# The second group norm's statistics as sums on ScalarE, none on VectorE, and new orders of the engines

### What is the reference?

```python
def reference(x, ...):                  # x: (8, 128, 16, 16) fp32
    x = conv_ref(x, bias, up, down)     # + bias, x2 upsample (12-tap FIR), leaky relu, downsample
    x_norm = group_norm(x, gn1, 32)     # 32 groups of 4 channels, over 16 x 16 pixels
    q, k, v = qkv_w @ x_norm + qkv_b    # 8 heads of 16, 256 positions
    a = softmax(q.T @ k / 4) @ v
    a = out_w @ a + out_b
    a = group_norm(a, gn2, 32)          # mean and variance of each group of 4 channels x 256 positions
    h, g = split(mlp1_w @ a)            # 512 each
    return x + mlp2_w @ (silu(h) * g)
```

### What does the change do?

`read_proj` lets ACT add up `attn` along the row while it writes it (`accum_out`), and a new ACT call, `square_attn(i)`, squares `attn` and adds up the squares. The two sums go where mean and mean of squares went; `read_means` scales by 1/256 in the copy that it makes anyway. `statistics` and `means` are gone from DVE, with `stat6` and two semaphores. `group_means` waits for the squares of the batch's last image. The lists of all five engines are written anew, from the middle of the front on; no matmul is added or removed.

```diff
@@ SP
-            rows(6)
             store(0)
             store(1)
+            rows(6)
+            store(2)
             rows(7)
...
@@ POOL
-            normalise(4)
+            for j in range(4, 7):
+                normalise(j)
             merge(0)
-            for j in range(5, 8):
-                normalise(j)
+            normalise(7)
...
@@ ACT
-                act.activation(dst, po[:, 0, 0:N], ACT.Identity, bias=out_bias[:, :]).then_inc(attn_ready, 1)
+                act.activation(dst, po[:, 0, 0:N], ACT.Identity, bias=out_bias[:, :], accum_out=mv[:, i, 0:1]).then_inc(attn_ready, 1)
+
+            def square_attn(i):
+                act.wait_ge(attn_ready, i + 1)
+                act.activation(y_squares[:, i % 2, :], attn[:, i, :], ACT.Square, accum_out=mv[:, i, 1:2]).then_inc(squares_ready, 1)
...
@@ PE, group_means
                 if n >= GN1:
-                    pe.wait_ge(mean_ready, n - GN1 + 1)
+                    pe.wait_ge(squares_ready, b1)
...
@@ DVE
-            def means(n):
-                s = slice(*GN_BATCHES[n])
-                dve.wait_ge(bn_raw, 2 * GN_BATCHES[n][1])
-                chain(dve.tensor_tensor(sq_d[:, s], mv[:, s, 0], mv[:, s, 0], ALU.mult))
-                dve.tensor_tensor(mv[:, s, 1], mv[:, s, 1], sq_d[:, s], ALU.add).then_inc(mean_ready, 1)
...
-                dve.tensor_copy(gs[:, b0:b1, :], gn_bank(n)[:, 0:2 * (b1 - b0)].rearrange("p (b s) -> p b s", s=2)).then_inc(gn_read, 1)
+                dve.tensor_scalar(gs[:, b0:b1, :], gn_bank(n)[:, 0:2 * (b1 - b0)].rearrange("p (b s) -> p b s", s=2),
+                                  1.0 / N, None, ALU.mult).then_inc(gn_read, 1)
...
-            def statistics(i):
-                ii = slice(i, i + 1) if isinstance(i, int) else bass.ds(i, 1)
-                dve.wait_ge(attn_ready, i + 1)
-                dve.bn_stats(stat6[:, ii, :].rearrange("p a s -> p (a s)"), attn[:, ii, :].rearrange("p a n -> p (a n)")).then_inc(bn_raw, 1)
-                dve.wait_ge(bn_raw, 2 * i + 1)
-                dve.bn_aggr(mv[:, ii, :].rearrange("p a s -> p (a s)"), stat6[:, ii, :].rearrange("p a s -> p (a s)")).then_inc(bn_raw, 1)
...
@@ PE, the list around the first scores
+            project_v(2)
             maxima(1, 5, 0)
             maxima(1, 5, 1)
-            turn_bias()
+            group_means(2)
             maxima(1, 6, 0)
             maxima(1, 6, 1)
             scores(0, 2, 0)
+            turn_bias()
             scores(0, 2, 1)
```

More of the change, by code:

```diff
@@ L669, in _ @@
             read_sums(4)
+            squash(3)
             spread_inverse(4)
-            read_rows(6)
-            squash(3)
-            for j in range(2, 8):
+            for j in range(2, 6):
                 exponentials(5, j)
@@ L1067, in _ @@
             maxima(3, 2, 0)
+            maxima(3, 2, 1)
             scores(1, 7, 0)
             scores(1, 7, 1)
-            maxima(3, 2, 1)
+            project_out(0)
+            project_qk(5)
+            maxima(3, 3, 0)
+            maxima(3, 3, 1)
+            scores(2, 0, 0)
+            scores(2, 0, 1)
+            maxima(3, 4, 0)
+            maxima(3, 4, 1)
+            scores(2, 1, 0)
+            scores(2, 1, 1)
             weigh(1, 0, 0)
@@ L1093, in _ @@
             scores(2, 3, 1)
+            turn_sums(1)
             maxima(3, 7, 0)
             maxima(3, 7, 1)
-            project_out(1)
             scores(2, 4, 0)
@@ L1112, in _ @@
             maxima(4, 2, 1)
-            group_means(3)
+            project_out(1)
+            scores(2, 7, 1)
             project_qk(6)
@@ L1238, in _ @@
             scores(5, 3, 1)
-            down_project(0, 0)
+            down_project(2, 0)
+            down_project(2, 1)
             turn_inverse(4)
+            down_project(3, 0)
+            down_project(3, 1)
+            scores(5, 4, 0)
+            scores(5, 4, 1)
+            scores(5, 5, 0)
+            scores(5, 5, 1)
+            up_project(4, 0, 0)
+            up_project(4, 0, 1)
+            project_out(4)
+            scores(5, 6, 0)
+            up_project(4, 1, 0)
+            scores(5, 6, 1)
+            scores(5, 7, 0)
+            scores(5, 7, 1)
+            maxima(6, 7, 1)
+            maxima(7, 0, 0)
+            maxima(7, 0, 1)
+            up_project(4, 1, 1)
+            up_project(5, 0, 0)
+            up_project(5, 0, 1)
+            turn_maxima(6)
+            weigh(5, 0, 0)
+            weigh(5, 0, 1)
+            weigh(5, 1, 0)
+            weigh(5, 1, 1)
+            down_project(4, 0)
+            down_project(4, 1)
+            turn_sums(5)
             maxima(7, 1, 0)
@@ L1273, in _ @@
+            scores(6, 2, 0)
+            maxima(7, 4, 0)
+            scores(6, 2, 1)
+            maxima(7, 4, 1)
+            scores(6, 3, 0)
+            scores(6, 3, 1)
+            project_out(5)
             maxima(7, 5, 0)
+            scores(6, 4, 0)
+            scores(6, 4, 1)
             maxima(7, 5, 1)
             maxima(7, 6, 0)
-            maxima(7, 6, 1)
-            up_project(4, 1, 0)
-            up_project(4, 1, 1)
-            weigh(5, 0, 0)
-            weigh(5, 0, 1)
-            weigh(5, 1, 0)
@@ L1282, in _ @@
-            weigh(5, 1, 1)
+            scores(6, 5, 0)
+            scores(6, 5, 1)
+            down_project(5, 0)
+            down_project(5, 1)
+            scores(6, 6, 0)
+            scores(6, 6, 1)
+            group_means(5)
+            maxima(7, 6, 1)
             maxima(7, 7, 0)
             maxima(7, 7, 1)
-            scores(6, 2, 0)
-            down_project(4, 0)
-            down_project(4, 1)
-            turn_sums(5)
-            turn_maxima(7)
-            scores(6, 2, 1)
-            scores(6, 3, 0)
```

570 lines of the change are left out of this document (256 added, 314 removed).

### What did one profiled run look like?

The page is one execution under the profiler, slowest core; times in us unless marked ns, Lnnn a source line. Parts: engine busy times, 40 slices in busy tenths (PEclk is TensorE's granted clock), DMA queues, the critical chain, the costliest instruction groups (busy, mean ns, idle before and its releaser), DMA issues.

```text
span 147.9 us, 3224 instructions
## 1 busy us (share of the span) xinstructions
PE 140.7 (95%) x1140; PEld 123.9 (84%) x1140; DVE 87.4 (59%) x197; ACT 91.2 (62%) x189; POOL 68.6 (46%) x134
## 2 busy tenths in 40 slices
PE   6969999999999997999999999999999999999993
PEld 5849989999999687789797897999799699779881
DVE  1742132168569497599769799685847333355341
ACT  6835798994459686586684963454567545933130
POOL 6006889982000896511890404950041893742700
PEclk9999999999999999999999999999999999999999
DMA  3699701661530250522505226001000100101021
GB/s 81 193 290 362 277 1 32 181 167 46 132 92 0 58 152 14 134 79 73 146 3 147 72 51 171 0 2 66 5 9 0 35 4 0 35 0 40 0 71 35
DMA packets 12367, 12.04 MB, mean 81 GB/s; under 512 B 1728, under 2 KB 11328, under 8 KB 12352
## 3 DMA queue, kind: packets, MB, share of 16 engines
q1 hardware_dynamic: 12208, 11.81, 27.6%
q10 hardware_dynamic: 144, 0.04, 0.1%
HBM read 4.44 MB, written 1.05 MB: 37 GB/s over the span
## 4 chain that ended last, share of the span: by engine, by line
PE 77%; SPq 9%; DMA 5%; issue 2%; POOL 2%; ACT 1%; DVE 1%; POOLq 0%; ACTq 0%
PE ps L830 10%; PE pm L804 10%; PE po L855 9%; PE px L931 9%; SPq L281 5%; PE pf L715 4%; PE pf L714 4%; PE pf L716 4%; DMA wqk_s<-in_wqk 3%; SPq L301 3%; PE px L786 2%; PE pf L732 2%; PE pf L764 2%; PE po L764 2%; PE po L879 2%
## 5 line engine op out<-in xcount | busy, mean ns | idle before, releaser
L1488 DVE TENSOR_REDUCE neg_max<-pm 128x2 f32<-128x512 f32 x64 | 41.9, 684 | 13.6 <-PE pm L804 13.3
L516 ACT ACTIVATE up_t<-ps 128x512 f32<-128x512 f32 x64 | 35.7, 596 | 16.1 <-PE po L855 8.2
L830 PE MATMUL ps<-q_stack,k_stack 128*128 128x256 f32 x128 | 28.1, 312 | 0.2 <-ACT up_t L516 0.2
L804 PE MATMUL pm<-k_stack,q_stack 127*128 127x256 f32 x128 | 26.3, 304 | 1.2 <-DMA k_stack<-qk_parts 1.2
L830 PEld LDWEIGHTS ps<-q_stack,k_stack 128*128 128x128 f32 x128 | 19.8, 190 | 2.8 <-ACT up_t L516 1.7
L804 PEld LDWEIGHTS pm<-k_stack,q_stack 127*128 127x128 f32 x128 | 19.1, 190 | 3.4 <-DMA k_stack<-qk_parts 1.4
L855 PE MATMUL po<-up_t,v_aug 128*32 128x256 f32 x256 | 15.5, 382 | 0.0
L931 PE MATMUL px<-win,w_s 128*128 128x256 f32 x56 | 15.4, 384 | 0.0
L714 PE MATMUL pf<-xm_hi,w_hi 128*128 128x256 f32 x44 | 13.6, 310 | 0.0
L716 PE MATMUL pf<-xm_hi,w_lo 128*128 128x256 f32 x44 | 12.4, 281 | 0.0
L715 PE MATMUL pf<-xm_lo,w_hi 128*128 128x256 f32 x44 | 12.3, 281 | 0.0
(11 more groups left out here) (136 smaller groups left out, 316.5 us busy)
## 6 DMA issues: line engine op xcount, KB each, us to landing
q_stack<-qk_parts SPq DMA_DIRECT2D x24, 128.0 KB, 2.5
k_stack<-qk_parts SPq DMA_DIRECT2D x24, 128.0 KB, 2.5
win<-in_xw SPq DMA_DIRECT2D x12, 128.0 KB, 5.3
win<-in_xw SPq DMA_DIRECT2D x6, 256.0 KB, 5.9
out<-win SPq DMA_DIRECT2D x8, 128.0 KB, 1.7
w_s<-in_w SPq DMA_DIRECT2D x1, 512.0 KB, 4.7
w_s<-in_w SPq DMA_DIRECT2D x1, 256.0 KB, 5.5
wqk_s<-in_wqk SPq DMA_DIRECT2D x1, 128.0 KB, 4.9
```

Of the source, the lines that this page charges most:

```text
L516: act.activation(probs[:, h // HALF, h % HALF, :, :].rearrange("p c n -> p (c n)"), ps[:, h % 2, :], ACT.Exp, scale=D ** -0.5).then_inc(pr ...
L804: return pe.matmul(pm[:, h % 2, c * N:(c + 1) * N], stack_rows(q_stack, i, slice(0, TOP))[:, h, c * 128:(c + 1) * 128], stack_rows(k_stack ...
L830: return pe.matmul(ps[:, h % 2, c * N:(c + 1) * N], stack_rows(k_stack, i, slice(0, TOP + 1))[:, h, c * 128:(c + 1) * 128], stack_rows(q_s ...
L1488: dve.tensor_reduce(neg_max[:, i % 2, 2 * h:2 * h + 2], pm[:, h % 2, :].rearrange("p (c n) -> p c n", c=2), AX.X, ALU.max, negate=True).th ...
```

### What were the times without the change?

| | |
|---|---|
| runs | 149.29, 149.92, 150.01 us; median 149.92 |
| the profiled execution's own time | 149.68 us |
| its span, first to last instruction | 147.9 us |
| PE busy | 140.7 us (95%), 1140 matmuls |
| ACT busy | 91.2 us (62%) |
| DVE busy | 87.4 us (59%) |
| POOL busy | 68.6 us (46%) |
| granted TensorE clock | 1.0 of full speed (2.4 GHz) throughout |

### Did it help?

Faster: a run takes 0.76% less time than it did.

The changed kernel takes **148.77 us** (median of 12 runs, 148.09 to 149.45), the kernel before 149.96 in the runs beside it (12 runs, 149.29 to 150.84). The ratio is 0.9924, with a 95% interval of 0.9897 to 0.9950: 0.8% faster, by 0.5 to 1.0. The time lies in the range given (148.0 to 150.9). The gain is larger than the 0.15 us forecast, and several terms of the sum missed: that the time fell into the range owes something to luck.

A forecast was written before the change was run, and what follows sets the result against it. PE, busy 95% of the span, was taken to set the pace. Image 0 -0.45, image 3 +0.1, to maxima(5,0) +0.4 and tail -0.2 sum to -0.15 on 149.68: 149.5 us, range 148.0 to 150.9.

The forecast's parts named there:

- I cost it at nothing: DVE's removed statistics, 6.4 us, lie beside PE's work; if that cover were gone, at most 0.9 us would count.
- The rival that DVE's relief counts for nothing: Rival that DVE's relief itself counts, PE waiting for DVE's maxima: no such wait seen, time as forecast, no chance given.
- No wait at `group_means`: ACT's way from project_out to the batch's last square takes 1.77 us; PE has 1.78 or more in the first four batches.
- the slower rival: Accumulator reads do not overlap after a bias activation, so PE waits at group_means: about +1.1, 150.6 us, chance 0.22.
- -0.45: Image 0's scores: more PE work between first and last score wins back half of the 0.93 us lost there.
- Which block it is goes by PE's count of matmuls: Images 3 and 5: instruction fetches fall as close behind scores(0,7) and scores(2,7) as before, needing 6.9 us again.
- The hold-up: At images 3 and 5 one transfer issue takes 1.68 or 1.72 us, not about 0.6, while instructions are fetched.
- the wait of 0.6 to 1.1 us ahead of `maxima(5, 0)`: A new PE wait before image 5's maxima, with 5.8 us of work against a need of 6.9.
- +0.4: From maxima(3,0) to maxima(5,0): PE loses 1.25 us altogether instead of 0.86.
- The faster rival: No issue is held up, so image 3 needs 5.9 us and loses 0.25: -1.65, 148.0 us, chance 0.28.
- The tail: End of the kernel: last scores further ahead of weigh(7), so the table load and squash come in time: -0.2.
- + 0.1: To maxima(3,0): 6.9 us needed again against 5.65 of PE's work instead of 5.79, so 1.29 lost.

The follow-up runs named there:

- e5: The changed kernel without the eight square_attn, the mean of squares coming from a constant that DVE writes once: 149.04 us, ratio 0.9951 to the kernel before.
- e1: The changed kernel's lists with the statistics back on DVE and no accumulators on ACT: 151.19 us, ratio 1.0101 to the kernel before.
- e2: The kernel before with its own lists, only the statistics moved to ACT, square_attn directly behind each read_proj: 151.22 us, ratio 1.0093.
- e6: The changed kernel with one PE call moved, project_qk(2) behind maxima(0,4) instead of ahead of it: 149.20 us, ratio 0.9953 to the kernel before.
- e9: The changed kernel run once more, unaltered: 149.01 us, ratio 0.9938 to the kernel before.
- e4: The changed kernel with 48 more PE instructions ahead of the first upsample: 149.30 us, ratio 0.9951 to the kernel before.
- e11: The changed kernel with group_means(3) ahead of scores(3,1) and read_means(3) ahead of reduce_max(4,4): 148.87 us, ratio 0.9917 to the kernel before.
- e10: The changed kernel with 0.9 us of PE's work moved ahead of maxima(3,0), and read_v(4) ahead of reduce_max(3,0) on DVE: 148.92 us, ratio 0.9915.

### Why was the prediction right, and where not?

**PE sets the pace, and the removed and added operations are beside it: right for the lists that came with them.** DVE has 5.5 us less (6.4 taken away), ACT 3.7 more (3 to 4 predicted), and leaving the squares out wins nothing (e5). But "I cost it at nothing" holds only there: e1 and e2 show each half on PE's path in lists not made for it, at 0.9 to 1.0% over before. The rival that DVE's relief counts for nothing was put too strongly: the relief was not seen to pay by itself, and the new lists lose without it.

**No wait at `group_means`: right.** ACT's timeline around image 1's projection, against the earlier trace rows; behind 66.80 + 0.43 us of `project_out(1)`:

```profile
67.27 0.48 ACT L549 ACTIVATE up_t<-po,out_bias 128x256 f32<-128x256 f32 x1 [0.45 <-PE po L890]
67.64 0.19 ACT L549 ACTIVATION_READ_ACCUMULATOR up_t<-po,out_bias 128x1 f32 x1
67.73 0.59 ACT L515 ACTIVATE up_t<-ps 128x512 f32<-128x512 f32 x1
68.21 0.41 ACT L553 ACTIVATE y_squares<-up_t 128x256 f32<-128x256 f32 x1
68.52 0.20 ACT L553 ACTIVATION_READ_ACCUMULATOR y_squares<-up_t 128x1 f32 x1
```

The exponential starts 0.46 us after `read_proj`, near the 0.47 that I had taken and far from the slower rival's 0.67, so that rival falls. The read overlaps, but it is not free, as I had read the earlier trace rows: without it, in the kernel before, the exponential followed 0.36 us after.

```profile
65.42 0.49 ACT L550 ACTIVATE up_t<-po,out_bias 128x256 f32<-128x256 f32 x1
65.78 1.11 ACT L516 ACTIVATE up_t<-ps 128x512 f32<-128x512 f32 x2
```

From 67.23 to the end of the read at 68.72 plus 0.05 it is 1.54 us, where I summed 1.77; `group_means(3)` came at 69.07.

**Image 0: -0.45 predicted, -0.56 measured, and cancelled by a term I did not have.** The front loses 0.57 more. PE waits there for DVE, which gets image 0's maxima in a bunch behind `project_qk(2)`, and with that wait taken away (e6) for ACT's `leaky(15)` at the same place. The change begins "from the middle of the front on", and the sum begins only at image 0's scores.

**Images 3 and 5: the step that failed** is "Which block it is goes by PE's count of matmuls, and both fetches fall as close behind `scores(0, 7)` and `scores(2, 7)` in the new list". The hold-up itself is real, but at image 3 its place is a draw of each execution: 336 or 354 matmuls for one program. Where the draw fell on image 3 again (e9), `maxima(3, 0)` followed 6.8 us behind `scores(0, 7)` (49.67 to 56.47), and the forecast had 6.9. At image 5 the new lists had the fetch ahead of `scores(2, 7)` in all ten profiles, where I had it 8 matmuls behind, so the wait of 0.6 to 1.1 us ahead of `maxima(5, 0)` did not come. That takes away the +0.4; the -0.34 has another source, for before PE did not wait for image 5's transfers either, in spite of the long issue. What it lost on the way, above all 0.40 us ahead of `scores(2, 6)`, where its list of waits has one for an exponential (L516), is gone:

```profile
PE ps L830 <- ACT up_t L516: 0.2, 1, 0.2
```

In its place stand 0.32 us ahead of `weigh(2)`, which I had put at 0.6 for a `read_means(3)` behind two maxima. e4, with the fetch on image 4's landing, lost 1.44 in this stretch, 0.76 of it ahead of `maxima(4, 0)`. The Trainium skill (Runtime: NRT & Kernel Launch, "Instruction fetch mechanics") says that the cost of crossing a 16 KiB boundary is mostly hidden. No view here shows PE waiting for a fetch; but an issue of `stack` on SP that meets one takes up to 1.1 us longer.

**The faster rival was half right.** No issue of image 3 or 5 was held up in the first profile, as it supposed, but image 3 then needed 6.5 us (49.65 to 56.15) and not 5.9, and lost 1.05 by the table and not 0.25. The fetch that missed the issues fell on the last landing, 3.23 us after its issue instead of 2.59. Where none fell on either (e4), the last transfer had landed 5.6 us after the first issue began, so that 5.9 was enough; PE came to `maxima(3, 0)` later than that, held up at `scores(1, 0)`.

**From 75 us on: 0 predicted, +0.09 measured. The tail: right in sign, mis-sized.** -0.2 predicted, -0.66 measured. I read 0.2 us of loss off one row; by the table it is 0.77, in some ten places of 0.05 to 0.14 us each, none of which is in the list of waits. With the statistics on DVE the new lists lose 0.52 there, 0.31 of it ahead of the last `group_means` (e1); with the sums on ACT the old lists lose 0.72 (e2, one execution). So the new order alone won 0.25, the sums alone next to nothing, and the two together 0.66. Which of the tail's moves does it was not tried alone.

In sum: -0.45 + 0.1 + 0.4 - 0.2 was forecast; +0.57 - 0.56 - 0.33 - 0.34 + 0.09 - 0.66 came. Over many executions image 3's part is about nothing: the two profiles of old lists lose 1.38 and 1.04 there, the six of the new lists that are unedited there (changed, e4, e5 but for the squares, e6, e9, e11) 1.05, 0.89, 1.74, 1.20, 1.34 and 0.98. What is left is the lists' own, -0.90 with image 5's -0.34, and comes near the medians' 1.1 to 1.2 (e9 and the first result). The old lists' side of this rests on two profiles. That the time came out in the range is in part luck: the front took back what image 0 won, the tail gave three times what was forecast, and image 5 gained where a loss was forecast.

### What carries over to other kernels?

Where one engine is busy for 95% of the span, price each call of its list and tabulate the time lost by stretch in both kernels: losses of 0.1 us that no list of waits shows made up the largest term here. Work that costs nothing in one order can stand on the path in another, so an operation moved to an idle engine and the order that makes room for it should be tested as a pair, and each alone. When a move takes one wait away, see what the next call then waits for: in the front a second wait, for another engine, ended at the same time. Run the same program twice before explaining a wait at a transfer: what differs between executions cannot be forecast from one of them, only bounded.

### What did the runs show of the hardware that was not expected?

An issue of `stack` on SP that begins while a 16 KB instruction fetch is in flight ends about 0.37 us after the fetch does (0.25 to 0.41 in 21 cases of 24), up to 1.72 us instead of 0.6; seven issues of `rows` and `store` were not held up. The transfers lose less than that: the last one then lands 2.4 to 2.6 us after its issue (before, e9), 2.4 where no fetch is near (e4), and 3.2 to 3.9 where a fetch falls on the landing instead (changed, e10, e5). The fetch comes at different places in two executions of one program, 1.3 us apart here.

The read of an accumulator behind an activation of 128x256 on ACT overlaps with the next activation, but puts it off by about 0.1 us: with the read behind it, `read_proj` is followed after 0.46 us (changed), without it after 0.36 (before).
